# A recommender with two attention layers: the place of the continuous fields, the banks of the first layer's keys, the form of the one-hots, a third row buffer

### What is the reference?

```python
onehot_fields = xx[onehot_i] * onehot_x[..., None]               # 20 fields
mh_fields = (xx[mh_i] * mh_x[..., None]).sum(axis=2)             # 2 bags of 50 rows
ctns_fields = ctns[..., None] * xy                               # 10 continuous fields
y = concatenate([onehot_fields, transpose(mh_fields, (1, 0, 2)), ctns_fields], axis=1)
for QW, Qb, KW, Kb, VW, Vb, RW, Rb in (layer1, layer2):          # 4 heads of 32
    Q, K, V = (reshape(y @ W.T + b) for W, b in ((QW, Qb), (KW, Kb), (VW, Vb)))
    A = softmax(einsum('bqhd,bkhd->bhqk', Q, K), axis=-1)
    y = relu(reshape(einsum('bhqk,bkhd->bqhd', A, V)) + y @ RW.T + Rb)
out = sigmoid(y.reshape(1024, -1) @ logitW.T + logitb)
```

### Which lines change?

Six things. `continuous(b + 1)` on VectorE is issued behind `shift(0, 2b + 1)` instead of at the end of the iteration. The first layer's keys are written to `ps_o1[0]` and `ps_o2`, and the other products share the four banks in a turn that leaves the keys out; waits are added to match. The one-hots of a batch of four pairs are made by three instructions over all four (compare, compare, multiply) instead of eight. There are three row buffers. The clearing of the diagonal tiles stands behind the first block's fields on VectorE, with a semaphore of its own, and the first bag product no longer waits for the constants. In the last iteration the second layer's scores and exponential come after the attention of the other layer, and `fields` waits for its bags later.

```diff
 CTNS_BLOCKS = 4
+ROW_BUFS = 3
...
 DMA = 16
-CONSTS = 9
+CONSTS = 5
 BANKS = 4
...
+SHARED = [use for use in USE if use[:2] != ("k", 0)]
+TURN = {use: n for n, use in enumerate(SHARED)}
+
...
-    return sum(hi - lo for n in range(b % 2, b + 1, 2) for lo, hi in parts_of(n)[c:c + 1])
+    return sum(hi - lo for n in range(b % ROW_BUFS, b + 1, ROW_BUFS) for lo, hi in parts_of(n)[c:c + 1])
...
         ctns_b = [sb(f"ctns_b{b}", [P, CTNS_BLOCKS * UNIT * CONT]) for b in range(2)]
-        rows = [sb(f"rows{b}", [P, SLOTS, EMB]) for b in range(2)]
+        rows = [sb(f"rows{b}", [P, SLOTS, EMB]) for b in range(ROW_BUFS)]
...
         consts_ready = sem("consts_ready")
-        gathered = [[sem(f"gathered{b}{c}") for c in range(2)] for b in range(2)]
+        diag_cleared = sem("diag_cleared")
+        gathered = [[sem(f"gathered{b}{c}") for c in range(2)] for b in range(ROW_BUFS)]
         scale_step = sem("scale_step")
...
         rows_ready = sem("rows_ready")
+        chunk_step = sem("chunk_step")
         hot_ready = sem("hot_ready")
...
         def bank(use):
-            return banks[USE[use] % BANKS]
+            if use[:2] == ("k", 0):
+                return (ps_o1[0], ps_o2)[use[2] % 2]
+            return banks[TURN[use] % BANKS]
...
             load_ctns(1)
-            sp.wait_ge(consts_ready, CONSTS)
+            sp.wait_ge(diag_cleared, 4)
             for b in range(BLOCKS + 1):
...
                     pool.wait_ge(idx_step, 6)
-                if b >= 2:
-                    pool.wait_ge(bank_filled, USE["fields", b - 2] + 1)
+                if b >= ROW_BUFS:
+                    pool.wait_ge(bank_filled, USE["fields", b - ROW_BUFS] + 1)
                 pool.sem_inc(pool_gate, 1)
...
                         pool.indirect_dma_start(
-                            rows[b % 2][:, t, :], None, a["xx"],
+                            rows[b % ROW_BUFS][:, t, :], None, a["xx"],
                             bass.IndirectOffsetOnAxis(ap=idx_all[:, at:at + 1].bitcast(U32), axis=0),
-                        ).then_inc(gathered[b % 2][c], DMA)
+                        ).then_inc(gathered[b % ROW_BUFS][c], DMA)
...
-                if USE[last_use] >= BANKS:
-                    pe.wait_ge(bank_drained, USE[last_use] - BANKS + 1)
+                if TURN[last_use] >= BANKS:
+                    pe.wait_ge(bank_drained, USE[SHARED[TURN[last_use] - BANKS]] + 1)
...
                 free_banks(("w", w, 1))
-                pe.wait_ge(hot_ready, w + 1)
+                pe.wait_ge(hot_ready, 2 * (w + 1))
                 pe.sem_inc(pe_gate, 1)
...
                 pe.wait_ge(rows_ready, b + 1)
-                if b in PRODUCT:
-                    pe.wait_ge(bank_drained, USE["bags", b] + 1)
                 pe.sem_inc(pe_gate, 1)
...
                         nc.tensor.matmul(y[half(h), :, t:ONEHOT:OH_SLOTS].rearrange("p s q -> p q s"),
-                                         rows[b % 2][:, t, :], picks[:, :, h * UNIT:(h + 1) * UNIT],
+                                         rows[b % ROW_BUFS][:, t, :], picks[:, :, h * UNIT:(h + 1) * UNIT],
                                          start=True, stop=True, tile_position=(0, h * HALF))
                 if b in PRODUCT:
+                    pe.wait_ge(bank_drained, USE["bags", b] + 1)
+                    pe.sem_inc(pe_gate, 1)
                     mine = bag_rows[PRODUCT.index(b) % 2][:, :].rearrange("p (f s) -> p f s", f=MULTI)
...
                             last = nc.tensor.matmul(y[half(h), :, ONEHOT:GATHERED].rearrange("p s f -> p f s"),
-                                                    rows[b % 2][:, t, :], sums[:, :, h * UNIT:(h + 1) * UNIT],
+                                                    rows[b % ROW_BUFS][:, t, :], sums[:, :, h * UNIT:(h + 1) * UNIT],
                                                     start=t == BAG_SLOTS[0], stop=t == BAG_SLOTS[-1],
...
                 pe.wait_ge(ctns_done, b + 1)
+
+                if b > 0:
+                    pe.wait_ge(relu_done[0], 2 * b - 1)
+                if b > 1:
+                    pe.wait_ge(relu_done[1], 2 * b - 3)
                 for i, m in ((1, "k"), (0, "q")):
-                    free_banks((m, 0, 2 * b + 1))
+                    if m == "q":
+                        free_banks((m, 0, 2 * b + 1))
                     pe.sem_inc(pe_gate, 1)
...
                     pe.wait_ge(relu_done[0], 2 * b)
+                pe.wait_ge(bank_drained, USE["k", 0, 2 * b] + 1)
                 pe.sem_inc(pe_gate, 1)
...
                         pe.wait_ge(relu_done[1], u)
+
+                    pe.wait_ge(bank_drained, USE["k", 0, min(2 * ((u + 3) // 2), UNITS - 2) + 1] + 1)
+                    pe.sem_inc(pe_gate, 1)
                     nc.tensor.matmul(to[:, :], w2[:, 3, :], y2[u % 2][:, :], start=True, stop=False)
...
                 batch(w)
+            bags(0)
             pe.wait_ge(layer_loaded, 4 * DMA)
...
             pe.wait_ge(consts_ready, CONSTS)
-            bags(0)
             fields(0)
...
                     project1(b)
-                if a_unit(2 * b - 2):
+                if a_unit(2 * b - 2) and a_block(b):
                     scores(1, 2 * b - 2)
...
                     scores(0, 2 * b)
+                if b == BLOCKS:
+                    scores(1, 2 * b - 2)
                 for w in FILLS.get((b, 0), ()):
...
                 batch(w)
+            bags(0)
             act.wait_ge(const_loaded, 5 * DMA)
             act.wait_ge(consts_ready, CONSTS)
-            bags(0)
             fields(0)
+            act.wait_ge(diag_cleared, 4)
             for b in range(BLOCKS + 2):
...
                     first_layer(b)
-                if a_unit(2 * b - 2):
+                if a_unit(2 * b - 2) and a_block(b):
                     exponential(1, 2 * b - 2)
...
                     relu(0, 2 * b - 1)
+                if b == BLOCKS:
+                    exponential(1, 2 * b - 2)
                 for w in FILLS.get((b, 0), ()):
...
                     dve.wait_ge(bank_filled, USE["w", w - 2, 1] + 1)
-                for j in range(BATCH):
-                    at = w * BATCH + j
-                    nc.vector.tensor_scalar(place_hot[w % 2][:, j, :], iota[:, :], bag_place[:, at:at + 1], None,
-                                            ALU.is_equal)
-                    last = nc.vector.tensor_scalar(chunk_hot[w % 2][:, j, :], iota[:, 0:CHUNKS],
-                                                   bag_chunk[:, at:at + 1], bag_x[:, at:at + 1],
-                                                   ALU.is_equal, ALU.mult)
-                last.then_inc(hot_ready, 1)
+                at = slice(w * BATCH, (w + 1) * BATCH)
+
+                def is_one(to, which, width):
+                    return nc.vector.tensor_tensor(
+                        to[:, :, :], iota[:, 0:width].unsqueeze(1).to_broadcast([P, BATCH, width]),
+                        which[:, at].unsqueeze(2).to_broadcast([P, BATCH, width]), ALU.is_equal)
+
+                is_one(chunk_hot[w % 2], bag_chunk, CHUNKS).then_inc(chunk_step, 1)
+                is_one(place_hot[w % 2], bag_place, P).then_inc(hot_ready, 1)
+                dve.wait_ge(chunk_step, w + 1)
+                nc.vector.tensor_tensor(chunk_hot[w % 2][:, :, :], chunk_hot[w % 2][:, :, :],
+                                        bag_x[:, at].unsqueeze(2).to_broadcast([P, BATCH, CHUNKS]),
+                                        ALU.mult).then_inc(hot_ready, 1)
             def scale(b, c):
-                mine = rows[b % 2]
+                mine = rows[b % ROW_BUFS]
                 lo, hi = parts_of(b)[c]
                 at = first_col(b)
-                dve.wait_ge(gathered[b % 2][c], gathers_so_far(b, c) * DMA)
+                dve.wait_ge(gathered[b % ROW_BUFS][c], gathers_so_far(b, c) * DMA)
                 done = nc.vector.tensor_tensor(
...
                 batch(w)
-            nc.vector.memset(k_diag1[:, :, :, :], 0.0).then_inc(consts_ready, 1)
-            for n in range(2):
-                nc.vector.memset(at_diag[n][:, :, :], 0.0).then_inc(consts_ready, 1)
-            nc.vector.memset(k_diag2[:, :, :], 0.0).then_inc(consts_ready, 1)
             dve.wait_ge(layer_loaded, 4 * DMA)
...
             continuous(0)
+            nc.vector.memset(k_diag1[:, :, :, :], 0.0).then_inc(diag_cleared, 1)
+            nc.vector.memset(at_diag[0][:, :, :], 0.0).then_inc(diag_cleared, 1)
+            nc.vector.memset(k_diag2[:, :, :], 0.0).then_inc(diag_cleared, 1)
+            nc.vector.memset(at_diag[1][:, :, :], 0.0).then_inc(diag_cleared, 1)
             for b in range(BLOCKS + 2):
...
                     shift(0, 2 * b + 1)
+                if a_block(b + 1):
+                    continuous(b + 1)
                 if a_block(b + 1) and len(parts_of(b + 1)) == 2:
...
                     normalise(1, 2 * b - 1)
-                if a_block(b + 1):
-                    continuous(b + 1)
                 if b == BLOCKS:
...
             sigmoid(1, LATE)
```

### Where does the old version spend its time?

One profiled execution on the slowest core, in us unless ns is written; L12 is line 12 of the kernel. 1 busy time (PEld: TensorE's weight loads), 2 busy tenths in 40 slices (PEclk: granted clock), 3 DMA queues, 4 the chain that ended last, 5 costly groups with the idle time before them and its releaser, 6 DMA issues.

```text
span 1087.6 us, 35936 instructions
## 1 busy us (share of the span) xinstructions
PE 909.2 (84%) x14992; PEld 645.6 (59%) x14992; DVE 819.2 (75%) x1834; ACT 615.1 (57%) x1071; POOL 648.9 (60%) x664
## 2 busy tenths in 40 slices
PE   5488888888988888988898898888889988888986
PEld 5466555655755565755565575556557655655654
DVE  7467688679767869857878976786888787678664
ACT  2144656465566556466556556565655666556553
POOL 6737756773776572775577577657757757771000
PEclk9979999989998999998999999899999999989987
DMA  9333333323333332343334333333333333333120
GB/s 190 82 41 73 72 80 70 89 71 56 87 77 87 71 79 40 97 76 71 71 80 93 54 90 72 81 82 76 85 52 105 71 75 83 76 75 65 40 60 21
DMA packets 56327, 81.92 MB, mean 75 GB/s; under 512 B 22184, under 2 KB 22696, under 8 KB 56168
## 3 DMA queue, kind: packets, MB, share of 16 engines
q1 hardware_dynamic: 33304, 54.61, 17.4%
q0 software_dynamic: 21120, 21.67, 15.9%
q10 hardware_dynamic: 1744, 3.35, 1.0%
HBM read 29.21 MB, written 0.00 MB: 27 GB/s over the span
## 4 chain that ended last, share of the span: by engine, by line
PE 42%; DVE 31%; issue 9%; DMA 8%; ACT 6%; SPq 4%; ACTq 0%; DVEq 0%
PE bank L391 7%; PE bank L431 7%; PE ps_s L477 7%; DMA k_diag<-kt 6%; PE bank L377 6%; PE ps_o L495 4%; DVE probs L776 4%; PE bank L457 3%; DVE row_sum L772 3%; DVE probs L765 3%; DVE row_max L761 3%; DVE rows L728 3%; SPq L303 3%; DVE chunk_hot L718 2%; ACT k_diag L617 2%
## 5 line engine op out<-in xcount | busy, mean ns | idle before, releaser
L359 POOL DMA_INDIRECT rows<-in_xx,idx_all x660 | 648.7, 983 | 333.1 <-issue 211.9
L761 DVE TENSOR_REDUCE row_max<-ps_s 128x16 f32<-128x512 f32 x128 | 86.2, 673 | 201.5 <-PE ps_s L477 195.5
L631 ACT ACTIVATE probs<-probs 128x512 f32<-128x512 f32 x128 | 80.7, 631 | 220.2 <-DVE probs L765 193.4
L617 ACT ACTIVATE k_diag<-bank,bias 32x512 f32<-32x512 f32 x256 | 173.2, 676 | 12.6 <-PE bank L457 9.0
L477 PE MATMUL ps_s<-k_diag,qt 128*32 128x128 f32 x4096 | 140.3, 278 | 27.6 <-DMA k_diag<-kt 24.4
L431 PE MATMUL bank<-y,w 64*128 64x512 f32 x256 | 90.9, 822 | 80.3 <-DVE y L753 63.7
L477 PEld LDWEIGHTS ps_s<-k_diag,qt 128*32 128x32 f32 x4096 | 107.5, 111 | 66.8 <-issue 62.0
L495 PEld LDWEIGHTS ps_o<-at_diag,v 128*32 128x32 f32 x4096 | 111.3, 111 | 59.2 <-issue 59.1
L495 PE MATMUL ps_o<-at_diag,v 128*32 128x128 f32 x4096 | 135.4, 278 | 8.4 <-issue 8.1
L457 PE MATMUL bank<-y,w 128*128 128x512 f32 x256 | 130.5, 633 | 1.8 <-ACT y L637 1.8
L718 DVE TENSOR_SCALAR chunk_hot<-iota,bag_chunk,bag_x 128x98 f32<-128x98 f32 x384 | 131.8, 344 | 0.0
(11 more groups left out here) (60 smaller groups left out, 1044.0 us busy)
## 6 DMA issues: line engine op xcount, KB each, us to landing
at_diag<-turned SPq DMA_DIRECT2D x512, 64.0 KB
k_diag<-kt SPq DMA_DIRECT2D x128, 128.0 KB
rows<-in_xx,idx_all POOLq DMA_INDIRECT x660
table<-in_table ACTq DMA_DIRECT2D x7, 448.0 KB, 17.0
ctns_b<-in_ctns SPq DMA_DIRECT2D x16, 160.0 KB
x_all<-in_x SPq DMA_DIRECT2D x1, 330.0 KB, 5.4
idx_all<-in_idx SPq DMA_DIRECT2D x1, 310.0 KB, 4.7
w<-in_w SPq DMA_DIRECT2D x2, 128.0 KB, 5.8
```

The costliest lines, as they stand in the source:

```text
L359: pool.indirect_dma_start(rows[b % 2][:, t, :], None, a["xx"], bass.IndirectOffsetOnAxis(ap=idx_all[:, at:at + 1].bitcast(U32), axis=0),). ...
L617: last = nc.scalar.activation(k_diag2[r, h, :], bank(("k", 1, u))[r, :], ACT.Identity, bias=bias[r, 5:6])
```

### How fast was the old version?

| | before |
|---|---|
| median of 3 executions | 1087.21 us (1083.7 to 1089.97) |
| the profiled execution: its time, its span | 1089.5 us, 1087.6 us |
| TensorE (PE) busy | 909.2 us, 84% |
| VectorE (DVE) busy | 819.2 us, 75% |
| ScalarE (ACT) busy | 615.1 us, 57% |
| GpSimd (POOL) busy | 648.9 us, 60% |
| mean granted TensorE clock | 0.946 of full speed |
| chain that ended last, by engine | PE 42%, DVE 31%, issue 9%, DMA 8%, ACT 6%, SPq 4% |

### What happened to the run time?

Run time went down by 3.0%.

The changed kernel takes 1054.45 us (median of 4, 1050.61 to 1055.3) against 1085.45 us of the kernel before on the same chip: a ratio of 0.9703, 95% interval 0.966 to 0.9747. That is 31 us less. The profiled execution took 1053.99 us with a span of 1051.7 us. Ratios compare executions in the faster of the chip's two states; two of the four executions with the wait for the bags put back (1069.77 and 1074.01 us) fell in the slower one.

The account below looks back on a forecast made before the run. The prediction took TensorE and VectorE waiting for each other at a block's end as the bound: 1087 - 38 - 8 - 4 = 1037 us, less 3 us for shorter bank waits: 1034 us, 1010 to 1060 in 8 of 10 cases.

Parts of the forecast that it names:

- The continuous fields and the keys' banks: At a block's end: the keys' two matmuls and the bank wait leave the chain, about 2 us per block, 38 us.
- shorter bank waits: Waits for banks that ScalarE had not drained get shorter: 3 us more, from 1037 to 1034 us.
- The blocks before a bag product: Blocks where TensorE is already late with the bag product: they gain little from the early fields and the keys' own banks.
- The one-hots: On VectorE: three instructions per batch save some 10 us over 96 batches, a third to a half on the chain: 4 us.
- The start: First bag product's 8.8 us wait for the clearing of the diagonals goes off the chain almost whole: 8 us.
- The third row buffer: Gives nothing by itself, since VectorE hardly waited for gathers.
- The way to the other side: Projections wait for ReLU, attention for the keys' drain, 0.7 us twice in 32 blocks; only the start gains: about 1100 us; slower 0.06.

### Why was the prediction right and where it was wrong?

The forecast said 1034 us, faster; measured were 1054.45 us, a ratio of 0.9703, 31 us less than before. The direction and the range of 1010 to 1060 us held, the account of where the time would go did not: of the 53 us forecast, 41 were to come from the early continuous fields and the keys' own banks together. With both put back and all else as changed the ratio was 0.9763 (0.9724 to 0.9801), so the pair is worth 0.6%, some 6.5 us, and the rest of the change 2.4%. That the time still fell in the range is partly luck: the pair was priced too high and the one-hots too low.

The main cause of the 31 us is two parts of about equal size, the one-hots and the keys' banks. The one-hots made by three instructions instead of eight, alone on the kernel before, gave a ratio of 0.9861 (0.979 to 0.9933), about 15 us; put back in the changed kernel they cost 0.9% (0.979 for 0.9703), and the loop in the traces was 13.3 us shorter in the one case and 14.4 us longer in the other. The banks of their own for the first layer's keys gave 1.2 to 1.3%, about 13 us: with the shared banks put back the ratio went from 0.9703 to 0.9825, and without the early continuous fields from 0.9633 to 0.9763. The move of the continuous fields, the change's first-named part, gave nothing alone (1.0008, 0.9977 to 1.0039), and beside the other parts both comparisons put it at a loss of 0.6 to 0.7% (0.9703 with it and 0.9633 without; 0.9825 and 0.9763 with shared banks), each within overlapping intervals. One row of ratios holds the whole: 0.9861 with the one-hots alone, 0.9763 with all but the pair, 0.9633 with the banks added, 0.9703 with the early fields too. The 1.0% of the second step belongs to the start, the late wait for the bags, the third row buffer and the last iteration; it is within the noise of the two runs, and no run parts it further.

- **The continuous fields and the keys' banks, forecast at 38 us and 3 more for shorter bank waits: the step that failed.** The forecast took about 2 us off the chain in each of 19 blocks, because TensorE's keys could be projected under ScalarE's drain. The projection did move, and the first scores behind it came 2.35 us earlier, just the size forecast. But the block does not end there. Next in VectorE's order is the max behind the second scores, which need the first layer's keys spread over the diagonal; their drain stands on ScalarE behind the second layer's three, their four transfers stand on SyncE behind the four of the last probabilities, and in one block followed through the trace the last one lands 3.24 us after its issue. So the second scores came only 0.87 us earlier in these blocks. With two of the four transfers of the keys left out, the kernel took 1021.34 us, a ratio of 0.9366, and 28 of the 31 us that its loop lost lay in the stretch up to the second scores: the arrival of the spread keys, not their projection, sets the end of a block.
- **The split of that term.** It was credited to the wait on the continuous fields, 63.7 us in the trace. With the fields moved alone, the same TensorE instructions waited 77.7 us for the drain of the second layer's keys, against 79.6 us for fields and drain together before: two conditions ended within 0.22 us of each other, and removing the later one left the other. The rows for this were in the forecast (fields at 530.99 us, drain at 530.77 us), read as a reason to have both parts and not as a reason to credit neither to the fields.
- **The place the fields moved to, priced at nothing.** Between the subtraction and the row sum of a softmax, where they now stand, VectorE has no gap in the 19 blocks: that stretch is 3.13 to 3.14 us with the fields early and 2.89 to 2.90 us with them late, in every pair of kernels that differ in this alone. That is 0.25 us per block, 4.7 us in all, off what the move gains elsewhere.
- **The blocks before a bag product, forecast to gain little.** Their first scores came 1.48 us earlier and their second 1.19 us, in 11 blocks, but not by the pair: with both its parts put back the second scores came 15.45 us behind the transposition, against 15.43 us in the changed kernel and 16.73 us with the one-hots alone changed. Of the other parts the third row buffer and the late wait for the bags can act there. With two buffers they came at 15.76 us, so the late wait is the likelier cause: TensorE's 6.9 us of waits for drained bags ahead of the gathered rows' products are gone. But with that wait put back the ratio was 0.9717 (0.9594 to 0.9839), which leaves its worth open. The banks' own 13 us lie in both kinds of blocks: with the fields late they brought the second scores from 11.13 to 10.76 us in the 19 and from 15.45 to 14.88 us in the 11.
- **The one-hots, forecast at 4 us: mis-sized more than threefold.** A batch fell from 1.72 to 1.52 us on VectorE, so 88 batches in the loop have 18 us less, where the forecast counted an estimated 10 for all 96. Its 1.6 us for a batch do not follow from the 0.69 us of a 512-element operation, which scale to 1.75 us and no gain; measured from start to start such an operation takes 0.60 us. With the one-hots alone the loop was 13.3 us shorter, not a third to a half of 10. The share of the chain over the whole span (31% for VectorE) says nothing of the stretch in which an instruction stands. Behind a block's last transposition, where half of the batches stand, VectorE waits for scores anyway, and that stretch kept its 391 us over 30 blocks; between two softmax steps, where the other half stands, VectorE is what the rest waits for, and that stretch went from 563.1 to 551.3 us, somewhat more than the 44 x 0.2 = 8.8 us of its batches. With the one-hots put back in the changed kernel the stretch between softmax steps grew from 560.7 to 568.8 us, the other from 361.4 to 363.4 us.
- **The start, forecast at 8 us: about 3 to 4 us.** From the program's begin to VectorE's first max it took 54.7 us and now 51.9 us; over the traces it is 53.9 to 56.5 us with the old start and 49.6 to 52.7 us with the new one. The bag product no longer waits for the cleared diagonals but for the table, which lands at 32.95 us; the start of the changed kernel's chain (start us, us, what):

```profile
8.08 24.87 DMA table<-in_table
...
33.20 7.22 PE bank L399 x196
```

  The wait was 8.8 us before and is 7.2 us now: under the removed releaser stood the next one.
- **The third row buffer, forecast at nothing: right.** With two buffers the ratio is 0.9684 (0.9608 to 0.976).
- **The way to the other side, waits of the output banks on ReLU and on the keys' drain, put at about 1100 us.** By its own terms (32 x 2 x 0.7 us, less the start's 8) it comes to 1124 us. The waits ahead of the attention products did grow, from 8.1 to 43.0 us, though the profile does not name what released them; they are no loss on the whole, as the banks are a gain in both comparisons.
- **Not forecast.** From the last block's second max to the end the kernel now takes 49.3 us instead of 46.3. The kernels that kept the old last iteration (one-hots alone, fields alone) took 46.0 and 46.1 us, those with the new one 49.3 to 51.4 us; that the new order of the last iteration costs these 3 us is only argued, no run put it back alone.

### What carries over to other kernels?

A long total of waits behind one releaser is worth only the distance to the next condition of the same instruction: look up when each of them ends, at the same place in the timeline, before pricing the wait. Then follow the freed work to the next thing that the slowest engine's order asks for (here the second scores, not the first), through queues that serve in order, a DMA queue among them. Ask as well what stands beside the place that work is moved to: 0.25 us in a full stretch, 19 times, took back part of a gain. And small instructions that are made in dozens on the engine that sets the pace can be worth more than the longest wait of the engine beside it (here 15 us against nothing for a wait of 63.7 us).

### What was not expected of the hardware?

Of the changed kernel and the one with the continuous fields put back, the one with the higher granted clock was not the faster. Two windows of 6 us around the projections of one block, the kernel before and then the changed one (busy time of PE, PEld, DVE, ACT, POOL, then the granted clock, the DMA share and GB/s):

```profile
499.00:505.00 6.00, 5.97 (x36) 3.48 (x40) 1.77 (x8) 3.75 (x7) 4.48 (x6) 0.50 0.43 110
```

```profile
502.00:508.00 6.00, 3.88 (x33) 2.00 (x32) 4.95 (x9) 5.94 (x11) 4.48 (x6) 1.00 0.34 85
```

Before, TensorE had stood idle for 3.37 us in one piece, and ran the projections at a granted clock of 0.50 (1.2 GHz); in the changed kernel the idle time is broken into 0.56 and 1.50 us, and the clock stays at 1.00 (2.4 GHz). The Trainium skill, "TensorE: Matmul & The Clock Gate", "What's actually happening", says that the throttled state is the default and activity releases it; the trace agrees, 0.50 against 1.00. Over the run the mean rose from 0.946 to 0.968. With the continuous fields put back it fell to 0.949, and the kernel took a ratio of 0.9633, no more. That the lower clock is free is not shown by this: the two kernels also differ in the 4.7 us of VectorE's time above, and among the four executions with the fields put back the shorter had the higher clock (1046.55 us at 0.956, 1056.77 us at 0.948), where cause and effect are not told apart.

A compare and multiply of 98 elements with two per-partition operands (`chunk_hot` before) took 0.24 us from start to start, more than the 0.19 us of the 128-element compare with one beside it (517.97, 518.21 and 518.40 us in the timeline of before). So one such instruction costs an estimated 0.14 us over its elements, at the slope of the larger operations (1.07 us for the 960 elements of `rows`, 0.61 us for the 512 of `z` in the chain of before, about 1.03 us per 1,000 elements). The Trainium skill, "Vector Engine (DVE) Microarchitecture Reference", section 5.2, gives 1.0417 ns per column and about 75 ns per instruction; the new instructions agree (0.60 us for 512 elements), the old `chunk_hot` does not. By those figures the eight instructions would take an estimated 1.54 us and the three an estimated 1.58 us, a loss, where the traces show 1.72 and 1.52 us: the measurement decides.
